# Two layers of a graph network on one core: index loads for four chunks in one DMA, and edges, seeds and results of stage two in pairs

## The chip, the cores and the metric

The kernel runs on one core of a Trainium2 chip. The metric is the device time of one launch in microseconds; the median of several runs is given, and beside it one execution that the hardware profiler recorded.

The engines are named as in the profile: PE (TensorE, matmul; PEld is its weight load), DVE (VectorE), ACT (ScalarE), POOL (GpSimd), SP (SyncE, which here only issues DMAs). SP and ACT issue plain DMAs, POOL issues the indirect ones, in which the rows to be fetched are given by a list of indices in SBUF. All of them run on the core's 16 DMA engines. A DMA adds 16 to its semaphore when it has landed.

## The reference

There are 3,125 nodes with 128 features, 53,125 edges (`src`, `dst`) sorted by `dst`, and 128 features for each edge. Cut to what matters:

```
h = relu(layernorm(x))
p = relu(h @ W_fs + b_fs)                       # 64 features
x = x + h @ W_gn + b_gn + segment_max(p[src], dst) @ W_gin + b_gin
h = relu(layernorm(x))
message = relu(h[dst] @ W1a + h[src] @ W1b + edge @ W1c + u[0] @ W1d + b1)
x = x + relu(h @ W2a + segment_sum(message, dst) @ W2b + u[0] @ W2c + b2)
```

Both layers reduce over the same sorted `dst`. In the second, each message needs one row of a table by `src` (gathered), one by `dst` (the same for a whole segment) and the edge's own product.

## The kernel before, in words

Edges are padded to 104 chunks of 512. `P` is 128, `CH` 512, `TPC` 4 (a chunk is four tiles of 128 edges), `TPG` 3, `RING` 4, `RING2` 8, `NCH` 104, `NCH1` 52.

**Before the stages** the node tables are made: `p_tab` in DRAM (64 features a node), later `b_tab` (128 features a node).

**Stage one** (52 steps, each with one chunk of the first and one of the second half of the edges): POOL's `gather1` fetches rows of `p_tab` with indirect DMAs of 128 rows (L531), six a step, or five in every fourth. The fourth tile isn't gathered: PE makes it by one-hot products (`make_rows`, L1279) and signals `row_made`, ACT copies it (`split_row`, L655), PE adds it into PSUM (L1311) and signals `rows_t`. DVE scans the running maximum of each segment (L941), PE turns it back, ACT stores it to `max_rows` (`store1`, L646). POOL's gather of step g waits for the load of its indices and for `rows_t` of step g-4, whose slot in `rows` it takes. Beside that SP writes zeros to `seed_rows` (`zero1`, L373), 512 KB a step.

**Between the stages** the maxima are fetched, the second norm and its products are made, `b_tab` is stored, and each segment's part by `dst` is scattered into `seed_rows` at the segment's first edge.

**Stage two** (104 chunks). For chunk c:
- SP (`feed2`) loads the chunk's edges into one of four slots (L463), then its seeds (L467), when `summed` shows that chunk c-4 has been summed; ahead of them, in the order of its queue, it loads the gather indices of chunk c (`pick2`, L454, 2 KB) into one of eight slots. The loads in order are therefore: indices c, edges c, seeds c, indices c+1, edges c+1, and so on, and indices c+1 go out behind the wait for chunk c-4.
- POOL (`gather2`, L577) waits for the indices and for `summed` of chunk c-8, and issues three indirect DMAs for an even chunk, four for an odd one. (The fourth tile of an even chunk is made by PE, `piece2`, L1444, half in each of two chunks, and copied by ACT, L721.)
- PE (`front2`) turns the seeds (L1401, signal `seeds_t`), multiplies the edges (L1406), adds the gathered rows (L1410; for an even chunk also L1415) and signals `summed`; then `spread2_src` (L1435), `piece2` (L1444, `piece_done`), and `back_2` of chunk c-1 (L1426, `back2`).
- DVE: `fill2` (L1095) spreads the seeds over the segment, `scan2` (L1117) of chunk c-1 sums the messages, `join2` (L1106) adds, `hots2` (L1134) makes the one-hots of the next chunk.
- ACT: relu (L703), copy of the turned sums into one of four slots of `back` (L710) and their store to `sum_rows` (L712), after a wait for the store that used the slot four chunks ago.

At the end POOL fetches each node's sum (L595, 25 indirect DMAs), PE multiplies, DVE adds, SP stores.

PE's order within a chunk is written out by hand:

```
def work2(i, k, last=False):
    front2(i, k)
    if k % SHARE == SHARE - 1 and not (last and k >= RING2 - 2 * SHARE):
        spread2_src(HOTS * i + k // SHARE + 1)
    if not (last and k >= RING2 - SHARE):
        piece2(i, k)
    if not (isinstance(i, int) and i == 0 and k == 0):
        back_2(i if k else i - 1, (k - 1) % RING2)
```

Of the kernel before, what the change touches and what calls it, by code (L numbers as in the profile page):

```python
# [22 lines left out]
P = 128  # L23
# [8 lines left out]
TPC = CH // P  # L32
RING = 4
RING2 = 8
# [5 lines left out]
TPG = TPC - 1  # L40
# [21 lines left out]
def gnn_program(nc, x, src1, src_hot1, src2, src_hot2, dst, edge_t, w_fs, b_fs, w_gn, b_gn, w_gin, b_gin, u, w1_t, b1,  # L62
# [6 lines left out]
    with ExitStack() as ctx:  # L69
# [122 lines left out]
        pick = sb("pick", [P, RING2, 2 * TPC], i32)  # L192
# [89 lines left out]
        pick1_loaded = sems("pick1_loaded", RING)  # L282
# [23 lines left out]
        pick2_loaded = sems("pick2_loaded", RING2)  # L306
        got2 = sems("got2_", RING2)
        edges_loaded = sems("edges_loaded", RING)
        seeds_loaded = sems("seeds_loaded", RING)
# [8 lines left out]
        stored2 = sems("stored2_", RING)  # L318
# [20 lines left out]
        def _(sp):  # L339
# [24 lines left out]
            def feed1(i, k):  # L364
                g = RING * i + k
                if not (isinstance(i, int) and i == 0):
                    sp.wait_ge(got1[k], 16 * gathers1(k, i))
                sp.dma_start(pick[:, k, 0:2 * TPG], src1[bass.ds(g, 1), :, :].rearrange("o p c -> (o p) c")
                             ).then_inc(pick1_loaded[k], 16)

            def zero1(i, k):
                g = RING * i + k
                sp.dma_start(seed_blocks[bass.ds(g, 1), :, :].rearrange("o p c -> (o p) c"), zeros[:, :]  # L373
                             ).then_inc(zeroed, 16)

            for k in range(RING):
                feed1(0, k)
# [30 lines left out]
            for k in range(RING):  # L408
                zero1(0, k)
# [4 lines left out]
            for k in range(RING):  # L414
                feed1(1, k)
                zero1(1, k)
# [5 lines left out]
            with sp.Fori(2, NCH1 // RING) as i:  # L422
                for k in range(RING):
                    feed1(i, k)
                    zero1(i, k)
# [21 lines left out]
            def pick2(i, k):  # L447
                c = RING2 * i + k
                if not isinstance(i, int):
                    each, more = gathers2(k)  # L450
                    sp.wait_ge(got2[k], 16 * (each * i + more))
                elif k < RING:
                    sp.wait_ge(got1[k], 16 * gathers1(k, NCH1 // RING))
                sp.dma_start(pick[:, k, 0:TPC], src2[bass.ds(c, 1), :, :].rearrange("o p c -> (o p) c")  # L454
                             ).then_inc(pick2_loaded[k], 16)

            def feed2(i, k):
                c, k4 = RING2 * i + k, k % RING
# [33 lines left out]
        def _(pool):  # L492
# [28 lines left out]
            def gather1(i, k):  # L521
# [1004 lines left out]
```

## Time and profile before

| | |
|---|---|
| median of 3 runs | 1406.23 us (1399.29 to 1421.12) |
| the profiled execution | 1408.24 us |
| its span | 1406.5 us |
| stage one | from about 60 to 570 us |
| stage two | from 654 us (first gather) to 1353 us (last rows added) |
| busy in the span | PE 978.8, DVE 806.6, POOL 728.4, ACT 228.4 us |

The span runs from the first to the last instruction of the profiled execution; times in the rows count from its start. Busy time of an engine doesn't contain its waits. Starts and durations are shown in microseconds; a wait is put down to the semaphore's sender where the profile finds one, and to "remote" or "issue" where it doesn't.

### The profile page before, as it was taken

How to read it: one execution, taken by the hardware profiler on the slowest of the kernel's cores; microseconds unless marked ns; L12 is line 12 of the kernel's file. 1: busy time of each engine (PE TensorE's matmuls, PEld its weight loads, DVE VectorE, ACT ScalarE, POOL GpSimd, SP SyncE). 2: the span in 40 equal slices, each digit the busy share in tenths (PEclk: the TensorE clock that was granted, in tenths of full speed). 3: DMA queues.
4: the chain of work that ended last, by engine and by line, in shares of the span. 5: the costliest groups of instructions: out<-in, count | busy, mean ns of one | idle time of the engine just before them, and what ended most of it. 6: DMA issues, size and time to landing. Idle time of an engine off the chain costs nothing. (4 is left out here: it accounts for less than half of the span.)

```text
span 1406.5 us, 21980 instructions
## 1 busy us (share of the span) xinstructions
PE 978.8 (70%) x7356; PEld 777.9 (55%) x7356; DVE 806.6 (57%) x1109; ACT 228.4 (16%) x431; POOL 728.4 (52%) x778
## 2 busy tenths in 40 slices
PE   7577777777767777352387769677788667677674
PEld 6466776676767767352254546355455444455453
DVE  6565656565656565344265657566566565566542
ACT  3001010101010101123021222122122211122111
POOL 5655555555555553637435455455555445445451
PEclk7698888888888889666689899799899898899886
DMA  5943233332323221236254455455455444555432
GB/s 116 263 147 105 91 102 93 96 99 92 102 90 105 91 89 44 73 124 215 75 159 153 137 160 179 128 168 165 147 178 172 144 151 144 150 160 159 144 100 61
DMA packets 132110, 181.79 MB, mean 129 GB/s; under 512 B 54077, under 2 KB 65206, under 8 KB 131950
## 3 DMA queue, kind: packets, MB, share of 16 engines
q1 hardware_dynamic: 85934, 102.61, 23.3%
q0 software_dynamic: 23680, 37.86, 11.3%
q10 hardware_dynamic: 22464, 40.90, 7.9%
q8 instruction: 19, 0.31, 0.1%
q14 instruction: 13, 0.11, 0.0%
HBM read 104.27 MB, written 77.05 MB: 129 GB/s over the span
## 5 line engine op out<-in xcount | busy, mean ns | idle before, releaser
L577 POOL DMA_INDIRECT rows<-b_tab,pick x365 | 346.2, 948 | 341.5 <-DMA pick<-in_src 166.8
L531 POOL DMA_INDIRECT rows<-p_tab,pick x300 | 296.6, 989 | 231.9 <-PE ps L1311 112.0
L1279 PE MATMUL ps<-same 128*128 128x192 bf16 x2600 | 281.0, 281 | 0.0
L1095 DVE TENSOR_TENSOR_SCAN fill<-same,fill,ps 128x512 f32<-128x512 f32 (+1 forms) x104 | 133.0, 1279 | 246.2 <-remote 197.4
L1279 PEld LDWEIGHTS ps<-same 128*128 128x128 bf16 x2600 | 263.5, 113 | 7.1
L1444 PE MATMUL ps<-place,p_out 128*128 128x384 bf16 x1275 | 232.8, 332 | 10.7 <-issue 10.6
L844 DVE TENSOR_TENSOR same<-ps,agg_t 128x6400 bf16<-128x6400 f16 x52 | 180.6, 3473 | 1.2 <-PE ps L1245 0.6
L941 DVE TENSOR_TENSOR_SCAN scan<-place,scan,ps 128x512 f32<-128x512 f32 (+1 forms) x52 | 66.6, 1280 | 191.9 <-PE ps L1311 191.9
L1426 PE MATMUL ps<-ident,scan 128*128 128x128 f32 x416 | 79.1, 319 | 138.3 <-DVE scan L1117 118.9
L1444 PEld LDWEIGHTS ps<-place,p_out 128*128 128x128 bf16 x1275 | 122.2, 100 | 85.7 <-issue 18.5
L1426 PEld LDWEIGHTS ps<-ident,scan 128*128 128x128 f32 x416 | 64.1, 208 | 160.5 <-DVE scan L1117 130.1
L1117 DVE TENSOR_TENSOR_SCAN scan<-same,scan,ps 128x512 f32<-128x512 f32 (+1 forms) x104 | 130.6, 1255 | 0.7 <-issue 0.7
L1406 PE MATMUL ps<-edges,w 128*128 128x512 f32 x208 | 123.1, 678 | 0.0
L655 ACT CAST row_parts<-ps 128x384 bf16<-128x384 f32 x52 | 24.9, 478 | 484.2 <-remote 453.8
L1311 PE MATMUL ps<-ident_bf,row_parts 128*128 128x128 bf16 x156 | 21.3, 258 | 115.2 <-ACT row_parts L655 115.2
L1134 DVE TENSOR_TENSOR p_out<-ps,agg_t 128x1536 bf16<-128x1536 f16 x102 | 100.4, 984 | 0.0
L703 ACT ACTIVATE ps<-msg 128x512 f32<-128x512 f32 x104 | 62.8, 604 | 201.1 <-DVE msg L1106 159.1
L1106 DVE TENSOR_TENSOR msg<-fill,ps 128x512 f32<-128x512 f32 x104 | 69.6, 669 | 32.3 <-remote 27.3
L1410 PEld LDWEIGHTS ps<-ident,rows 128*128 128x128 f32 x365 | 50.8, 152 | 66.1 <-issue 66.1
L1401 PE MATMUL ps<-ident,seeds 128*128 128x128 f32 x416 | 72.2, 303 | 20.1 <-DVE place L1165 20.1
L1311 PEld LDWEIGHTS ps<-ident_bf,row_parts 128*128 128x128 bf16 x156 | 10.6, 108 | 130.7 <-ACT row_parts L655 130.6
L710 ACT COPY back<-ps 128x512 f32<-128x512 f32 x104 | 60.8, 585 | 112.9 <-remote 94.9
(149 smaller groups left out, 986.3 us busy)
## 6 DMA issues: line engine op xcount, KB each, us to landing
seed_rows<-seeds SPq DMA_DIRECT2D x52, 512.0 KB
edges<-in_edge_t SPq DMA_DIRECT2D x104, 256.0 KB
seeds<-seed_rows SPq DMA_DIRECT2D x104, 256.0 KB
sum_rows<-back ACTq DMA_DIRECT2D x104, 256.0 KB
max_rows<-back ACTq DMA_DIRECT2D x52, 256.0 KB
rows<-b_tab,pick POOLq DMA_INDIRECT x365
same<-same_dram SPq DMA_DIRECT2D x6, 944.0 KB
rows<-p_tab,pick POOLq DMA_INDIRECT x300
```

What stands on the lines that cost most here:

```text
L531: nc.gpsimd.indirect_dma_start(out=rows[:, k, j, half * FE:(half + 1) * FE], out_offset=None, in_=p_tab[:, :], in_offset=bass.IndirectOffs ...
L577: nc.gpsimd.indirect_dma_start(out=rows[:, k, j, :], out_offset=None, in_=b_tab[:, :], in_offset=bass.IndirectOffsetOnAxis(ap=pick[:, k, j ...
L844: nc.vector.tensor_tensor(hot_src[:, k % 2, :, :, :], src_ps.unsqueeze(1).to_broadcast([P, NT, 2, P]), node_wide[:, :, :].unsqueeze(2).to_ ...
L1095: nc.vector.tensor_tensor_scan(fill[:, k % 2, :], same2[:, bass.ds(CH * c, CH)], bank[k % 2], fill[:, (k + 1) % 2, CH - 1:CH], ALU.mult, A ...
L1106: nc.vector.tensor_tensor(msg[:, k % 2, :], fill[:, k % 2, :], bank[2 + k % 2], ALU.add).then_inc(pre_ready, 1)
L1117: nc.vector.tensor_tensor_scan(scan[:, k % 2, :], same2[:, bass.ds(CH * c, CH)], bank[2 + k % 2], scan[:, (k + 1) % 2, CH - 1:CH], ALU.mul ...
L1134: nc.vector.tensor_tensor(hot_src2[:, g.start:g.stop, :], src_ps2.unsqueeze(1).to_broadcast([P, len(g), P]), node_wide[:, g.start:g.stop, ...
L1279: last = nc.tensor.matmul(row_ps[:, half * NSPLIT * FE:(half + 1) * NSPLIT * FE], hot_src[:, k % 2, t, half, :], parts[:, t, :], start=(t ...
L1401: last = nc.tensor.transpose(bank[k % 2][:, j::TPC], seeds[:, k4, j, :], ident[:, :])
L1406: nc.tensor.matmul(bank[2 + k % 2], w1[:, 2, :], edges[:, k4, :], start=True, stop=False)
L1426: last = nc.tensor.transpose(bank[4 + k % 2][:, j * P:(j + 1) * P], scan[:, k % 2, j::TPC], ident[:, :])
L1444: last = nc.tensor.matmul(row_ps2, hot_src2[:, t, :], b_parts[:, t, 0:NSPLIT * F], start=(t == 0), stop=(t == NT - 1))
```

## The change

- Stage one: two buffers of indices, each for four steps. SP loads four steps' indices by one DMA (12 KB), two such loads ahead at the start, and later one when the step that ends the buffer's last use has been gathered. POOL waits for indices at every fourth step.
- Stage one: the zeros for `seed_rows` go out in two DMAs of 1 MB per four steps in place of four of 512 KB.
- Stage two: two buffers of indices, each for four chunks, and one load (8 KB) for each. The load for chunks m to m+3 stands in SP's queue behind the edges and seeds of chunks m-4 and m-3, whose issue waits for `summed` of chunk m-7; it also waits until the buffer's last chunk has been gathered. POOL waits for indices at every fourth chunk.
- Stage two: edges of two chunks come by one DMA (512 KB), and so do the seeds; they go out when `summed` shows chunk c-3 summed, where c is the even chunk of the pair. PE waits on one semaphore for each pair of slots.
- Stage two: ACT copies each chunk as before but stores two chunks by one DMA, after the odd one, and waits for an earlier store only at even chunks.

The diff, without the hunks that only change the number of semaphores:

```
-        pick = sb("pick", [P, RING2, 2 * TPC], i32)
+        pick1 = sb("pick1", [P, 2, RING, 2 * TPG], i32)
+        pick2 = sb("pick2", [P, 2, RING, TPC], i32)
...
-            def feed1(i, k):
-                g = RING * i + k
-                if not (isinstance(i, int) and i == 0):
-                    sp.wait_ge(got1[k], 16 * gathers1(k, i))
-                sp.dma_start(pick[:, k, 0:2 * TPG], src1[bass.ds(g, 1), :, :].rearrange("o p c -> (o p) c")
-                             ).then_inc(pick1_loaded[k], 16)
-
-            def zero1(i, k):
-                g = RING * i + k
-                sp.dma_start(seed_blocks[bass.ds(g, 1), :, :].rearrange("o p c -> (o p) c"), zeros[:, :]
-                             ).then_inc(zeroed, 16)
-
-            for k in range(RING):
-                feed1(0, k)
+            def feed1(four, b, first=False):
+
+                if not first:
+                    sp.wait_ge(got1[RING - 1], 16 * gathers1(RING - 1, four - 1))
+                sp.dma_start(pick1[:, b, :, :], src1[bass.ds(RING * four, RING), :, :].rearrange("g p c -> p g c")
+                             ).then_inc(pick1_loaded[b], 16)
+
+            def zero1(four):
+
+                for k in range(0, RING, 2):
+                    sp.dma_start(seed_blocks[bass.ds(RING * four + k, 2), :, :].rearrange("g p c -> p g c"),
+                                 zeros[:, :].unsqueeze(1).to_broadcast([P, 2, zeros.shape[-1]])).then_inc(zeroed, 16)
+
+            def feed_picks2(pair, b, seen=None):
+
+                if seen is not None:
+                    each, more = gathers2((b + 1) * RING - 1)
+                    sp.wait_ge(got2[(b + 1) * RING - 1], 16 * (each * seen + more))
+                sp.dma_start(pick2[:, b, :, :], src2[bass.ds(RING * (2 * pair + b), RING), :, :].rearrange("g p c -> p g c")
+                             ).then_inc(pick2_loaded[b], 16)
+
+            for b in range(2):
+                feed1(b, b, first=True)
...
-            for k in range(RING):
-                zero1(0, k)
+            zero1(0)
...
-            for k in range(RING):
-                feed1(1, k)
-                zero1(1, k)
+            zero1(1)
+            for b in range(2):
+                feed_picks2(0, b)
...
-            with sp.Fori(2, NCH1 // RING) as i:
-                for k in range(RING):
-                    feed1(i, k)
-                    zero1(i, k)
+            with sp.Fori(1, NCH1 // RING // 2) as i:
+                for b in range(2):
+                    feed1(2 * i + b, b)
+                    zero1(2 * i + b)
+            feed1(NCH1 // RING - 1, 0)
+            zero1(NCH1 // RING - 1)
...
-            def pick2(i, k):
-                c = RING2 * i + k
-                if not isinstance(i, int):
-                    each, more = gathers2(k)
-                    sp.wait_ge(got2[k], 16 * (each * i + more))
-                elif k < RING:
-                    sp.wait_ge(got1[k], 16 * gathers1(k, NCH1 // RING))
-                sp.dma_start(pick[:, k, 0:TPC], src2[bass.ds(c, 1), :, :].rearrange("o p c -> (o p) c")
-                             ).then_inc(pick2_loaded[k], 16)
-
             def feed2(i, k):
                 c, k4 = RING2 * i + k, k % RING
-                if not isinstance(i, int):
-                    pick2(i, k)
-                if not isinstance(i, int) or k >= RING:
-                    sp.wait_ge(summed, c - RING + 1)
-                sp.dma_start(edges[:, k4, :], edge_t[bass.ds(c, 1), :, :].rearrange("o p c -> (o p) c")
-                             ).then_inc(edges_loaded[k4], 16)
-                if isinstance(i, int) and k == 0:
+                peeled = isinstance(i, int) and i == 0
+                if k == 2 and not peeled:
+                    feed_picks2(i, 1, seen=i)
+                if k == RING + 2 and not (isinstance(i, int) and i > 0):
+                    feed_picks2(i + 1, 0, seen=i + 1)
+                if k % 2:
+                    return
+                if not peeled or k >= RING:
+                    sp.wait_ge(summed, c - RING + 2)
+                sp.dma_start(edges[:, k4:k4 + 2, :], edge_t[bass.ds(c, 2), :, :].rearrange("o p c -> p o c")
+                             ).then_inc(edges_loaded[k4 // 2], 16)
+                if peeled and k == 0:
                     sp.wait_ge(seeded, 16 * NT)
-                sp.dma_start(seeds[:, k4, :, :].rearrange("p r f -> p (r f)"),
-                             seed_chunks[bass.ds(c, 1), :, :].rearrange("o p c -> (o p) c")
-                             ).then_inc(seeds_loaded[k4], 16)
-
-            for k in range(RING2):
-                pick2(0, k)
+                sp.dma_start(seeds[:, k4:k4 + 2, :, :].rearrange("p o r f -> p o (r f)"),
+                             seed_chunks[bass.ds(c, 2), :, :].rearrange("o p c -> p o c")
+                             ).then_inc(seeds_loaded[k4 // 2], 16)
+
             for k in range(RING2):
                 feed2(0, k)
-            with sp.Fori(1, NCH // RING2) as i:
+            with sp.Fori(1, NCH // RING2 - 1) as i:
                 for k in range(RING2):
                     feed2(i, k)
+            for k in range(RING2):
+                feed2(NCH // RING2 - 1, k)
...
-            def gather1(i, k):
-                g = RING * i + k
-                pool.wait_ge(pick1_loaded[k], 16 * i + 16)
-                if not isinstance(i, int):
+            def gather1(four, b, k, loads):
+                g = RING * four + k
+                first = isinstance(four, int)
+                if k == 0:
+                    pool.wait_ge(pick1_loaded[b], 16 * loads)
+                if not first:
                     pool.wait_ge(rows_t, g - RING + 1)
                 pool.sem_inc(turn, 1)
                 for j in range(TPG):
                     for half in range(2):
-                        if not isinstance(i, int) and (k, j, half) == (XK, XJ, 1):
+                        if not first and (k, j, half) == (XK, XJ, 1):
...
+                            in_offset=bass.IndirectOffsetOnAxis(ap=pick1[:, b, k, 2 * j + half:2 * j + half + 1], axis=0),
                         ).then_inc(got1[k], 16)
...
             for k in range(RING):
-                gather1(0, k)
-            with pool.Fori(1, NCH1 // RING) as i:
+                gather1(0, 0, k, 1)
+            with pool.Fori(0, NCH1 // RING // 2) as i:
                 for k in range(RING):
-                    gather1(i, k)
+                    gather1(2 * i + 1, 1, k, i + 1)
+                for k in range(RING):
+                    gather1(2 * i + 2, 0, k, i + 2)
...
             def gather2(i, k):
                 c = RING2 * i + k
-                pool.wait_ge(pick2_loaded[k], 16 * i + 16)
+                if k % RING == 0:
+                    pool.wait_ge(pick2_loaded[k // RING], 16 * i + 16)
                 if not isinstance(i, int):
                     pool.wait_ge(summed, c - RING2 + 1)
...
-                if not (isinstance(i, int) and c < RING):
-                    act.wait_ge(stored2[k4], 32 * i + 16 * (k // RING))
+                if k % 2 == 0 and not (isinstance(i, int) and c < RING):
+                    act.wait_ge(stored2[k4 // 2], 32 * i + 16 * (k // RING))
                 nc.scalar.copy(back[:, k4, :], bank[4 + k % 2]).then_inc(copied2, 1)
-                act.wait_ge(copied2, c + 1)
-                act.dma_start(sum_chunks[bass.ds(c, 1), :, :].rearrange("o p c -> (o p) c"), back[:, k4, :]
-                              ).then_inc(stored2[k4], 16)
+                if k % 2:
+                    act.wait_ge(copied2, c + 1)
+                    act.dma_start(sum_chunks[bass.ds(c - 1, 2), :, :].rearrange("o p c -> p o c"),
```

## Rows read from the trace of the kernel before

**Rows 1.** Busy time by stretch (columns: stretch, length, PE, PEld, DVE, ACT, POOL, clock, DMA, GB/s)

```profile
312.00:512.00 200.00, 149.66 (x1525) 140.67 (x1523) 121.74 (x138) 19.34 (x40) 112.64 (x114) 0.85 0.30 95
712.00:1304.00 592.00, 442.30 (x2559) 294.13 (x2558) 360.21 (x410) 123.37 (x226) 299.93 (x318) 0.89 0.52 156
```

**Rows 2.** Table of waits (columns: waiter, releaser, total us, times, longest)

```profile
DVE fill L1095 <- remote: 197.4, 28, 24.0
...
POOL rows L577 <- DMA pick<-in_src: 166.8, 31, 8.4
...
POOL rows L531 <- PE ps L1311: 112.0, 36, 7.4
```

**Rows 3.** Table of waits of SP's queue

```profile
SPq L368 <- DMA rows<-p_tab,pick: 388.1, 44, 9.4
SPq L463 <- remote: 263.7, 30, 25.0
```

**Rows 4.** Timeline of POOL in stage two (start, duration, what, idle before)

```profile
1136.32 0.94 POOL L577 DMA_INDIRECT rows<-b_tab,pick  x1 [6.17 <-DMA pick<-in_src]
...
1148.81 0.94 POOL L577 DMA_INDIRECT rows<-b_tab,pick  x1 [0.30 <-issue]
1156.51 0.94 POOL L577 DMA_INDIRECT rows<-b_tab,pick  x1 [6.76 <-PE ps L1415]
...
1168.02 0.94 POOL L577 DMA_INDIRECT rows<-b_tab,pick  x1 [0.30 <-issue]
```

**Rows 5.** Timeline of PE in stage two

```profile
1139.97 0.60 PE L1401 MATMUL ps<-ident,seeds 128*128 128x128 f32 x4
...
1151.83 1.13 PE L1426 MATMUL ps<-ident,scan 128*128 128x128 f32 x4 [7.80 <-issue]
```

**Rows 6.** Timeline of DVE in stage two

```profile
1149.32 1.28 DVE L1095 TENSOR_TENSOR_SCAN fill<-same,fill,ps 128x512 f32<-128x512 f32 x1 [8.80 <-remote]
...
1171.06 1.28 DVE L1095 TENSOR_TENSOR_SCAN fill<-same,fill,ps 128x512 f32<-128x512 f32 x1 [8.46 <-remote]
```

**Rows 7.** Timeline of SP in stage two

```profile
1152.23 0.33 SPq L463 DMA_DIRECT2D edges<-in_edge_t  x1
...
1153.23 0.33 SPq L454 DMA_DIRECT2D pick<-in_src  x1
1155.87 0.33 SPq L463 DMA_DIRECT2D edges<-in_edge_t  x1
...
1171.18 0.33 SPq L463 DMA_DIRECT2D edges<-in_edge_t  x1
...
1178.32 0.33 SPq L463 DMA_DIRECT2D edges<-in_edge_t  x1
```

**Rows 8.** Timeline of POOL in stage one

```profile
300.04 0.94 POOL L531 DMA_INDIRECT rows<-p_tab,pick  x1 [2.89 <-issue]
...
321.02 0.94 POOL L531 DMA_INDIRECT rows<-p_tab,pick  x1 [3.19 <-PE ps L1311]
```

**Rows 9.** Timeline of ACT in stage one

```profile
308.83 0.48 ACT L655 CAST row_parts<-ps 128x384 bf16<-128x384 f32 x1 [9.64 <-remote]
...
328.28 0.48 ACT L655 CAST row_parts<-ps 128x384 bf16<-128x384 f32 x1 [7.96 <-remote]
```

**Rows 10.** Timeline of SP at the start of stage two

```profile
696.20 0.33 SPq L463 DMA_DIRECT2D edges<-in_edge_t  x1
...
703.31 0.33 SPq L463 DMA_DIRECT2D edges<-in_edge_t  x1
...
712.56 0.34 SPq L463 DMA_DIRECT2D edges<-in_edge_t  x1
...
721.13 0.33 SPq L463 DMA_DIRECT2D edges<-in_edge_t  x1
```

**Rows 11.** Tile `rows` (min/median/max ns, first and last start us)

```profile
L1410 PE MATMUL ps<-ident,rows x365: 272/273/421, 669.5 to 1353.1; 128*128 128x128 f32 x183
```

**Rows 12.** Part 3 of the page: queue of SP (packets, MB, share)

```profile
q1 hardware_dynamic: 85934, 102.61, 23.3%
```

More of the change, by code:

```diff
@@ L281, in gnn_program @@
         zeroed = sem("zeroed")
-        pick1_loaded = sems("pick1_loaded", RING)
+        pick1_loaded = sems("pick1_loaded", 2)
         got1 = sems("got1_", RING)
@@ L305, in gnn_program @@
         seeded = sem("seeded")
-        pick2_loaded = sems("pick2_loaded", RING2)
+        pick2_loaded = sems("pick2_loaded", 2)
         got2 = sems("got2_", RING2)
-        edges_loaded = sems("edges_loaded", RING)
-        seeds_loaded = sems("seeds_loaded", RING)
+        edges_loaded = sems("edges_loaded", 2)
+        seeds_loaded = sems("seeds_loaded", 2)
         seeds_t = sem("seeds_t")
@@ L317, in gnn_program @@
         copied2 = sem("copied2")
-        stored2 = sems("stored2_", RING)
+        stored2 = sems("stored2_", 2)
         agg2_turned = sem("agg2_turned")
@@ L532, in gather1 @@
                             out=rows[:, k, j, half * FE:(half + 1) * FE], out_offset=None, in_=p_tab[:, :],
-                            in_offset=bass.IndirectOffsetOnAxis(ap=pick[:, k, 2 * j + half:2 * j + half + 1], axis=0),
+                            in_offset=bass.IndirectOffsetOnAxis(ap=pick1[:, b, k, 2 * j + half:2 * j + half + 1], axis=0),
                         ).then_inc(got1[k], 16)
             for k in range(RING):
-                gather1(0, k)
-            with pool.Fori(1, NCH1 // RING) as i:
+                gather1(0, 0, k, 1)
+            with pool.Fori(0, NCH1 // RING // 2) as i:
                 for k in range(RING):
-                    gather1(i, k)
+                    gather1(2 * i + 1, 1, k, i + 1)
+                for k in range(RING):
+                    gather1(2 * i + 2, 0, k, i + 2)
             pool.wait_ge(rows_known, 1)
@@ L554, in _ @@
                     ).then_inc(agg_got[ORDER[q]], 16)
-            pool.wait_ge(zeroed, 16 * NCH1)
+            pool.wait_ge(zeroed, 16 * (NCH1 // 2))
             for q, g in enumerate(MID_GROUPS):
@@ L578, in gather2 @@
                         out=rows[:, k, j, :], out_offset=None, in_=b_tab[:, :],
-                        in_offset=bass.IndirectOffsetOnAxis(ap=pick[:, k, j:j + 1], axis=0),
+                        in_offset=bass.IndirectOffsetOnAxis(ap=pick2[:, k // RING, k % RING, j:j + 1], axis=0),
                     ).then_inc(got2[k], 16)
@@ L707, in store2 @@
                 act.wait_ge(back2, c + 1)
-                if not (isinstance(i, int) and c < RING):
-                    act.wait_ge(stored2[k4], 32 * i + 16 * (k // RING))
+                if k % 2 == 0 and not (isinstance(i, int) and c < RING):
+                    act.wait_ge(stored2[k4 // 2], 32 * i + 16 * (k // RING))
                 nc.scalar.copy(back[:, k4, :], bank[4 + k % 2]).then_inc(copied2, 1)
-                act.wait_ge(copied2, c + 1)
-                act.dma_start(sum_chunks[bass.ds(c, 1), :, :].rearrange("o p c -> (o p) c"), back[:, k4, :]
-                              ).then_inc(stored2[k4], 16)
+                if k % 2:
+                    act.wait_ge(copied2, c + 1)
+                    act.dma_start(sum_chunks[bass.ds(c - 1, 2), :, :].rearrange("o p c -> p o c"),
+                                  back[:, k4 - 1:k4 + 1, :]).then_inc(stored2[k4 // 2], 16)
             def split_row2(i, k):
@@ L746, in _ @@
             store2(NCH // RING2 - 1, RING2 - 1)
-            for k in range(RING):
-                act.wait_ge(stored2[k], 16 * (NCH // RING))
-                act.sem_inc(copied2, 1)
+            for s in range(2):
+                act.wait_ge(stored2[s], 16 * (NCH // RING))
+                act.sem_inc(copied2, 2)
             for q, g in enumerate(GROUPS):
@@ L1396, in front2 @@
                 hot = k % SHARE == 0 and not (peeled and k == 0)
-                pe.wait_ge(seeds_loaded[k4], 32 * i + 16 * (k // RING) + 16)
+                pe.wait_ge(seeds_loaded[k4 // 2], 32 * i + 16 * (k // RING) + 16)
                 if not peeled or k >= 2:
@@ L1402, in front2 @@
                 last.then_inc(seeds_t, 1)
-                pe.wait_ge(edges_loaded[k4], 32 * i + 16 * (k // RING) + 16)
+                pe.wait_ge(edges_loaded[k4 // 2], 32 * i + 16 * (k // RING) + 16)
                 if not peeled or k >= 2:
```

## The prediction

> **What bounds the kernel now.** I read the busy times first. In a steady piece of stage one and one of stage two no engine is busy all the time: PE 150 of 200 us and 442 of 592 us, POOL 113 and 300, and the DMA engines are busy for 0.30 and 0.52 of it [rows 1]. So something waits in turns, and the table of waits is next. In stage two POOL loses 166.8 us to the small index loads, and DVE's `fill2` loses 197.4 us in 28 waits, 7 us each, to a releaser that the view calls "remote", which on a one-core program means that the named engine had long been done [rows 2]. The queue's own waits say the same of SP: 263.7 us at L463, where it waits for `summed` [rows 3].
>
> Then the timeline, engine by engine. POOL issues 11 gathers without a pause from 1136.32, and 10 from 1156.51 [rows 4]. PE has turned the seeds of chunk 71 by 1140.6 (start 1139.97, 0.60 us) and the trace shows it idle for 7.8 us until 1151.83 [rows 5]. DVE's `fill2(71)` needs nothing but those transposes and its own last scan, yet starts at 1149.32; `fill2(74)` starts at 1171.06 after 8.46 us [rows 6]. SP passes the `summed` of chunk 71 only at 1152.23 [rows 7]. So what PE signals is not seen while POOL works through a long run of gathers, and everybody resumes when the run is done. How long the run holds is regular: 11 gathers, 1136.32 to 1152.23, are 15.9 us, 1.45 each; 10 gathers, 1156.51 to 1171.06, are 14.6, 1.45 each [rows 4, 6, 7]. Stage one has the same figure: six gathers 300.04 to 308.83 (8.8 us), five 321.02 to 328.28 (7.3 us), where ACT's L655 waits for PE's `row_made` [rows 8, 9]. I take as the rule of this kernel: **a run of n gathers holds PE's signals back until n x 1.45 us after its start**, except that those of its first three us pass and a few leak later (`fill2(71)` 2.9 us before `summed(71)`). Why the chip does so the trace doesn't tell; the rest needs only that it does.
>
> Without a hold stage two takes 4.3 us a chunk (SP's L463 at 712.56 and 721.13, two chunks) [rows 10]. From 696.20 to the last transposes at 1353.1 there are 102 chunks [rows 10, 11]: 6.44 us each. The missing 2.1 us are the holds.
>
> **What sets the length of a run** is how much POOL has been allowed when it starts. Now SP loads the indices of chunk c+1 right behind the edges of chunk c, so behind `summed(c-4)`: POOL is granted one chunk (3 or 4 gathers) each time PE sums one. Runs are of 3, 7, 10 or 11 gathers.
>
> **The change, part by part.** *Indices of stage two in fours.* The wait before chunks m to m+3 (m a multiple of 4) is for one load, which SP issues behind the pair of edges and seeds that waits for `summed(m-7)`. POOL had been stopped for want of it since the end of the last block; the row buffers of m to m+2 are free by then or within 3 us, and that of m+3 soon after, so POOL then issues **all 14 gathers of the four chunks in one run**: 14 x 1.45 = 20.3 us. Now the period of a block:
> - The run itself: 20.3 us. In it PE's chain gets through `summed` of the chunk it had begun and, at the end, of one more.
> - From there to the `summed` that triggers the next load. If nothing leaked, the chain fill, scan, transposes back, front must run: 7.1 us, twice over (1171.18 to 1178.32, 696.20 to 703.31) [rows 7, 10]. If the seeds' signal leaked some us early, 3.6 us (1152.23 to 1155.87) [rows 7]. If the sum itself leaked early, 0, for the next one is then ready at the end.
> - From the trigger to POOL's first gather: now 4.3 us (1152.23 to 1156.51) [rows 4, 7]. The load will stand behind two chunks' edges and seeds in place of one's, 0.52 MB more; SP's queue moved 102.61 MB in 23.3% of the span, 313 GB/s [rows 12], so 1.7 us more: 6.0 us.
>
> Sum: 20.3 + 3.6 + 6.0 = **29.9 us per block of four**; the ends are 26.3 (leak of the sum) and 33.4 (no leak). I take the middle, for its row is the one of the longest runs that I show, 11 gathers. 29.9 / 4 is 7.5 us a chunk against 6.44.
>
> The time line: the first eight chunks' gathers are one long run in either kernel, and its hold ends at 696.20 [rows 10]. The next load is triggered there, so POOL starts block 8 at 702.2. Twenty-three periods later block 100, the last, starts: 702.2 + 23 x 29.9 = 1389.9. In it `summed(97)` comes at 29.9 - 6.0 = 23.9, and six chunks more follow without gathers in the way, 6 x 4.3 = 25.8: 1439.6. Before it is 1353.1 + 0.3 [rows 11]. **+86 us**. With 26.3 it is 1353, or 0; with 33.4 it is 1524, +170. What follows (the 25 gathers of `agg2` and the last products) hangs on the last chunks in either kernel and keeps its length.
>
> *Indices of stage one in fours:* 0. POOL's wait there is for PE [rows 2], one chunk at a time, and each run stays at 5 or 6 gathers, as each chunk still waits for its `rows_t`. SP sits 388.1 us in its wait for the gathers' landing before it loads the next indices [rows 3], so neither its issues nor its waits are on the path; now it loads a block ahead. If POOL did come to wait, runs would become 23 gathers, as in stage two; the load is issued four chunks ahead, 40 us, so I exclude it.
>
> *Zeros in two writes of 1 MB per block:* 0. They now go out together, 2 MB or 6.7 us at the same 313 GB/s, beside one chunk's gathers, which PE wants three chunks (30 us) later. The cover gone would cost at most those 6.7 us for 13 blocks, 87 us.
>
> *Edges and seeds in pairs:* 0. They are issued when `summed(c-3)` is seen, two chunks (8.6 us) before PE wants them. Issue to landing is under 3.3 us for the index load behind one chunk's edges and seeds (1153.23 to 1156.51) [rows 4, 7], so the pair lands by 0.4 + 3.3 + 1.7 = 5.4 us. If that cover went, PE would wait at each of 52 pairs; it has 3 us in hand, more at a slower pace.
>
> *Stores in pairs:* 0. ACT's copy of an even chunk waits for a store issued three chunks earlier, 12.9 us at the free pace, and issues on ACT halve. The waits on fewer semaphores and the fewer issues of SP and ACT are gains of engines that are idle: 0, at most a few us below.
>
> One rule of the notes bears on this sum. The run is priced at 1.45 us a gather by when its waiters resume; gathers start every 1.25 us (1136.32 to 1148.81, ten steps) [rows 4]. The Trainium skill (Perfetto Trace Analysis, GPSIMD Engine Instruction) says to time GpSimd instructions by start-to-start spacing and not by their reported duration. By that rule a run of 14 would be 17.5 us, the period 27.1 and the change +19 us; the trace speaks for 1.45, as in four runs of four lengths nobody resumed after n x 1.25.
>
> **The rivals.**
> 1. *Batching pays* (faster). POOL's 166.8 us of waits for indices vanish, it may run up to eight chunks ahead, and follows PE one chunk at a time in short runs, its own work becoming the bound: 3.5 x 1.45 = 5.1 us a chunk for 95 chunks instead of 6.44, -127 us: 1279. It decides if the load for the next block lands before POOL has used up the last one. For it: the buffers do allow it. Against: the load waits for `summed(m-7)`, and while a run holds the sums back it can't be issued. The Trainium skill (DMA: Bandwidth & Descriptors, Rules for kernel authors) is on this rival's side: it says to coalesce small transfers, since under 64 KB one mostly pays overhead; an index load here is 2 KB.
> 2. *Even.* Signals leak more in a run of 20 us than in one of 16, or what holds them depends on something that the change takes away, so the period is near 26.3: 1353, no change, 1406.
> 3. *Full hold* (much slower). The run begins 6 us after the trigger, so PE's next signals fall later into the run than now and none leaks: 33.4, 1406 + 170 = 1576.
> 4. *The pairs come late:* up to 3 us for each of 52 pairs on top. The holds give it cover; I count it to 3.
>
> **How the numbers follow.** Chances: forecast 0.48, batching pays 0.15, even 0.22, full hold 0.15. The profiled execution took 1408.24 us with a span of 1406.5, and the median of the runs is 1406.23, so the sum is 1406.5 + 86 = 1493 in span and the same for the median: **1493 us**. The three runs before spread from 1399 to 1421, so about 2% (28 us) is what can be told from no change; 28 us is a period of 27.5. Range for 8 in 10: it must reach the even case with a little spread, 1380, and half of the full hold, 1565. Slower by over 2%: 0.48 + 0.15 = 0.63; within 2%: 0.21; faster 0.16.
>
> **What would show it.** In the profile after, stage two's gathers should stand in runs of 14 about 30 us apart, starts of POOL 6 us behind an issue of SP's edges; the waits of POOL L577 for the index load should be some 23 of 12 us (29.9 less 14 x 1.25), longer and fewer; DVE's fill should lose more to late signals, near 300 us; and stage one should end at the same time within 3 us. Runs of 3 or 4 gathers with 5 us a chunk would show rival 1. I am wrong if signals pass inside long runs, or if the hold is bound to the number of gathers in a chunk and not to the run's length.

## The result, and the profile after

| | before | changed |
|---|---|---|
| median of 10 runs each | 1406.16 us (1388.46 to 1421.12) | 1517.11 us (1508.7 to 1535.4) |
| span of the profiled execution | 1406.5 us | 1521.9 us |

The ratio is 1.083, with a 95% interval of 1.078 to 1.088: slower, by 111 us against the 86 forecast.

The same two stretches as in [rows 1], in the changed kernel. In stage one the busy times agree within 0.2 us (PE 149.7 in both, POOL 112.5 for 112.6), the clock is 0.85 in both, and the DMA share is 0.29 for 0.30. In stage two every engine is busy for less of the same 592 us, PE 394 against 442, and the granted clock is 0.81 against 0.89.

```profile
312.00:512.00 200.00, 149.71 (x1546) 141.63 (x1545) 121.80 (x140) 19.34 (x40) 112.47 (x114) 0.85 0.29 89
712.00:1304.00 592.00, 394.47 (x2138) 257.44 (x2139) 302.02 (x342) 103.90 (x192) 247.72 (x263) 0.81 0.42 130
```

The table of waits after, to be laid beside [rows 2, 3] (L1107 is `fill2`, L588 and L539 are the gathers of stage two and one, L469 the edges, L369 stage one's index load).

```profile
DVE fill L1107 <- remote: 312.2, 26, 23.9
POOL rows L588 <- DMA pick<-in_src: 292.6, 21, 16.8
...
POOL rows L539 <- PE ps L1323: 146.2, 48, 7.4
...
POOL rows L539 <- issue: 76.5, 251, 0.3
```

```profile
SPq L469 <- PE ps L1422: 509.6, 32, 23.6
SPq L369 <- DMA rows<-p_tab,pick: 375.6, 10, 38.8
SPq L469 <- remote: 106.6, 5, 40.5
```

POOL's waits for indices were to become fewer with batching. They did (31 to 21), and yet rose from 166.8 to 292.6 us. The late signals to `fill2` rose from 197.4 to 312.2 us. The two sums overlap in time, so they are not to be added. Stage one only looks different: POOL's wait for PE rose there from 112.0 to 146.2 us, but what stands under "issue" fell by as much (111.0 before, 76.5 now), and together they are 223.0 and 222.7 us.

One block of four chunks in the timeline shows both. POOL (start, duration, what, idle before):

```profile
1101.85 0.94 POOL L588 DMA_INDIRECT rows<-b_tab,pick  x1 [12.43 <-DMA pick<-in_src]
...
1118.08 0.94 POOL L588 DMA_INDIRECT rows<-b_tab,pick  x1 [0.30 <-issue]
1135.38 0.94 POOL L588 DMA_INDIRECT rows<-b_tab,pick  x1 [16.35 <-DMA pick<-in_src]
```

DVE's `fill2` in the same block:

```profile
1121.90 1.28 DVE L1107 TENSOR_TENSOR_SCAN fill<-same,fill,ps 128x512 f32<-128x512 f32 x1 [14.79 <-remote]
...
1126.59 1.28 DVE L1107 TENSOR_TENSOR_SCAN fill<-same,fill,ps 128x512 f32<-128x512 f32 x1 [0.67 <-PE ps L1413]
```

PE: the transposes of seeds for that `fill2` (L1413), then the transposes back (L1438), which need the scan behind it:

```profile
1102.01 0.63 PE L1438 MATMUL ps<-ident,scan 128*128 128x128 f32 x4
...
1106.38 0.63 PE L1438 MATMUL ps<-ident,scan 128*128 128x128 f32 x4
1106.85 0.60 PE L1413 MATMUL ps<-ident,seeds 128*128 128x128 f32 x4
...
1124.48 1.12 PE L1438 MATMUL ps<-ident,scan 128*128 128x128 f32 x4 [10.36 <-DVE scan L1129]
...
1131.83 0.63 PE L1438 MATMUL ps<-ident,scan 128*128 128x128 f32 x4
```

SP:

```profile
1129.19 0.37 SPq L469 DMA_DIRECT2D edges<-in_edge_t  x1
...
1130.39 0.37 SPq L383 DMA_DIRECT2D pick<-in_src  x1
```

POOL issues 14 gathers from 1101.85 without a pause. PE has turned the seeds by 1107.45, but `fill2`, which waits only for these and for its own last one, starts at 1121.90, 20.05 us after the run began, which is 14 x 1.43. A second `fill2` and its sum follow, SP sees that at 1129.19 and sends edges, seeds and indices, and POOL starts 6.2 us later. All 24 blocks have such a run of 14, though in some a signal passes before its end (the last section has the times): the run starts at 697.23 for the first and 1416.32 for the last, 23 periods of **31.27 us**.

What the end looks like (compare [rows 11]):

```profile
L1422 PE MATMUL ps<-ident,rows x365: 272/273/421, 664.3 to 1464.6; 128*128 128x128 f32 x183
```

### The profile page after: what moved, and what is told of

It is laid out like the page before. It is cut to its first block and busy times, and to the rows that moved or that the text cites. A ratio compares the mean times of both kernels' runs of the same rounds, so it can differ in the third digit from the quotient of the medians.

```text
span 1521.9 us, 21044 instructions
## 1 busy us (share of the span) xinstructions
PE 1005.3 (66%) x7356; PEld 791.4 (52%) x7356; DVE 806.9 (53%) x1109; ACT 227.4 (15%) x431; POOL 728.5 (48%) x778
## 3 DMA queue, kind: packets, MB, share of 16 engines
q0 software_dynamic: 23680, 37.86, 10.6%
## 5 line engine op out<-in xcount | busy, mean ns | idle before, releaser
L588 POOL DMA_INDIRECT rows<-b_tab,pick x365 | 346.2, 949 | 439.3 <-DMA pick<-in_src 292.6
L539 POOL DMA_INDIRECT rows<-p_tab,pick x300 | 296.5, 988 | 228.5 <-PE ps L1323 146.2
L1107 DVE TENSOR_TENSOR_SCAN fill<-same,fill,ps 128x512 f32<-128x512 f32 (+1 forms) x104 | 133.0, 1279 | 363.5 <-remote 312.2
L1456 PE MATMUL ps<-place,p_out 128*128 128x384 bf16 x1275 | 256.2, 357 | 8.6 <-issue 8.6
L1438 PE MATMUL ps<-ident,scan 128*128 128x128 f32 x416 | 78.0, 317 | 167.6 <-DVE scan L1129 132.9
L1456 PEld LDWEIGHTS ps<-place,p_out 128*128 128x128 bf16 x1275 | 130.7, 106 | 97.5 <-issue 37.7
L1438 PEld LDWEIGHTS ps<-ident,scan 128*128 128x128 f32 x416 | 65.9, 208 | 186.4 <-issue 122.5
L1323 PE MATMUL ps<-ident_bf,row_parts 128*128 128x128 bf16 x156 | 21.4, 258 | 122.3 <-ACT row_parts L666 122.3
L1413 PE MATMUL ps<-ident,seeds 128*128 128x128 f32 x416 | 73.0, 305 | 20.7 <-DVE place L1177 20.7
L1427 PE MATMUL ps<-ident_bf,row_parts 128*128 128x128 bf16 x153 | 18.4, 233 | 90.0 <-issue 66.1
```

Source lines behind the costliest of these rows:

```text
L539: nc.gpsimd.indirect_dma_start(out=rows[:, k, j, half * FE:(half + 1) * FE], out_offset=None, in_=p_tab[:, :], in_offset=bass.IndirectOffs ...
L588: nc.gpsimd.indirect_dma_start(out=rows[:, k, j, :], out_offset=None, in_=b_tab[:, :], in_offset=bass.IndirectOffsetOnAxis(ap=pick2[:, k / ...
L1107: nc.vector.tensor_tensor_scan(fill[:, k % 2, :], same2[:, bass.ds(CH * c, CH)], bank[k % 2], fill[:, (k + 1) % 2, CH - 1:CH], ALU.mult, A ...
L1413: last = nc.tensor.transpose(bank[k % 2][:, j::TPC], seeds[:, k4, j, :], ident[:, :])
L1438: last = nc.tensor.transpose(bank[4 + k % 2][:, j * P:(j + 1) * P], scan[:, k % 2, j::TPC], ident[:, :])
L1456: last = nc.tensor.matmul(row_ps2, hot_src2[:, t, :], b_parts[:, t, 0:NSPLIT * F], start=(t == 0), stop=(t == NT - 1))
```

## The experiments

The runs' lengths below are counted in POOL's timeline: gathers with less than a microsecond between them. The ratios are given with their 95% intervals; most rest on four runs of the edited kernel. Four batches ran, each with runs of the kernel before on its own chip (medians 1379.47, 1403.36, 1405.68 and 1407.81 us), so kernels are compared by their ratios to it.

### Batch 1: where the slow-down is, and what takes it away

**Only the index loads of stage two in fours**, in the kernel before (`feed_picks2` as in the change):

```
-                if not isinstance(i, int):
-                    pick2(i, k)
+                if k == 2 and not peeled:
+                    feed_picks2(i, 1, seen=i)
+                if k == RING + 2 and not (isinstance(i, int) and i > 0):
+                    feed_picks2(i + 1, 0, seen=i + 1)
```

> The kernel before with one part of the change: stage two's gather indices for four chunks by one load, which stands behind the edges of chunk m-3, so behind summed(m-7). Stage one, the zeros, the edges, seeds and results stay as before, one chunk each. Theory (a run of n gathers holds PE's signals until about n x 1.45 us after its start, and a block of four is one run of 14): nearly all of the 111 us is here. The index load has 1 or 2 us less data ahead of it than in the changed kernel, so the period may be 29 to 31 us in place of 31.3, or now and then split in 10 and 4: 1450 to 1510 us. Rival 'the pairs do it' (edges and seeds of two chunks come late, or their stores): 1406 us, no change.

Measured: 1515.6 us, ratio 1.103 (1.093 to 1.114), 24 runs of 14 gathers, one for each block behind the first eight chunks, from 682.9 to 1406.2, 31.4 us apart. The 1450 to 1510 us that were expected are 1.03 to 1.07 of 1406, so it came out slower than that. In 23 of the 24 blocks a late `fill2` goes on 19.8 to 20.1 us after the run's start. Its wait for `fill2`'s signal:

```profile
DVE fill L1099 <- remote: 321.0, 26, 23.4
```

**The change without that part:** everything changed, but stage two's indices one chunk at a time (`feed_pick2` loads one chunk's, as `pick2` before).

```
-                if k == 2 and not peeled:
-                    feed_picks2(i, 1, seen=i)
-                if k == RING + 2 and not (isinstance(i, int) and i > 0):
-                    feed_picks2(i + 1, 0, seen=i + 1)
+                if not peeled:
+                    feed_pick2(i, k)
```

> The changed kernel, but with stage two's gather indices loaded chunk by chunk, in SP's order between the pairs of edges and seeds; all else of the change stays. POOL is now granted two chunks at a time, when a pair's wait has passed. Theory: runs of 7 gathers and some of 14, so between the two kernels, 1410 to 1490 us. Rival 'the pairs do it': 1517 us, as the changed kernel.

Measured: 1365.63 us, ratio 0.988 (0.983 to 0.994). So the whole slow-down lies in one of the five parts, and the others together gain 1.2%, which I had put at 0. Its gathers stand in 40 runs of 7 and only three of 14, where the kernel before has 18 runs of 10 or more: sums are now asked for in pairs, and so index loads go out in pairs. The waits of `fill2` are no smaller, though, so where the 1.2% comes from isn't shown:

```profile
DVE fill L1104 <- remote: 206.9, 44, 23.9
POOL rows L585 <- DMA pick<-in_src: 153.3, 25, 23.3
```

**Shorter runs by a stricter permission.** The changed kernel with its loads untouched, but POOL may gather chunk c only when c-5 is summed, in place of c-8. This *adds* a wait.

```
-                    pool.wait_ge(summed, c - RING2 + 1)
+                    pool.wait_ge(summed, c - 4)
```

> The changed kernel with one number different: POOL gathers chunk c only when chunk c-5 has been summed (before and after: c-8). The indices are long there when that happens, so POOL is granted one chunk at a time and may run ahead less. Theory: runs of 3, 4 or 7 gathers, short holds, about 5.6 us a chunk in place of 7.7: about 1320 us, faster than both kernels. Rival 'run-ahead' (gathers that come too late or too slowly are what PE waits for): less run-ahead can only cost, 1517 us or more. Rival 'the pairs do it': 1517 us.

Measured: 1309.04 us, ratio 0.951 (0.941 to 0.961), 12% below the changed kernel by the ratios. Runs are of 3, 4 and 7, with one of 10. Its wait, and stage two from 720 to 1220 us, in which PE is busy for 0.82 of the time (0.75 in the stretch of [rows 1]):

```profile
DVE fill L1107 <- remote: 154.4, 36, 23.5
```

```profile
720.00:1220.00 500.00, 412.37 (x2430) 274.70 (x2429) 342.89 (x391) 117.10 (x219) 288.59 (x306) 0.93 0.57 177
```

**Earlier loads.** The changed kernel, each load of four chunks' indices one block earlier in SP's queue (behind the sum of m-11, not m-7):

```
-                if k == 2 and not peeled:
-                    feed_picks2(i, 1, seen=i)
+                if k == 2 and not (isinstance(i, int) and i > 0):
+                    feed_picks2(i + 1, 0, seen=i + 1)
                 if k == RING + 2 and not (isinstance(i, int) and i > 0):
-                    feed_picks2(i + 1, 0, seen=i + 1)
+                    feed_picks2(i + 1, 1, seen=i + 1)
```

> The changed kernel with each load of four chunks' indices issued one block (four chunks) earlier in SP's queue, behind summed(m-11), as soon as its buffer is free; POOL's permission to run eight chunks ahead stays. So POOL no longer stops for indices and is granted chunks one at a time by the sums. Theory: runs of 3 to 7 and about 5.7 us a chunk: about 1330 us. Rival 'the pairs do it': 1517 us. Rival 'the wait for indices as such costs' (without any hold): POOL's own work bounds, 5.1 us a chunk, 1280 us.

Measured: 1302.0 us, ratio 0.946 (0.936 to 0.956); 30 runs of 7, 28 of 3 or 4, one of 10. Both edits turn the loss into a gain over the kernel before, one by adding a wait and one by removing one. In both the runs are short, and one of 7 ends its hold at half the time of one of 14:

```profile
1147.38 0.94 POOL L588 DMA_INDIRECT rows<-b_tab,pick  x1 [1.80 <-PE ps L1427]
...
1155.28 0.94 POOL L588 DMA_INDIRECT rows<-b_tab,pick  x1 [0.30 <-issue]
```

```profile
1153.22 0.60 PE L1413 MATMUL ps<-ident,seeds 128*128 128x128 f32 x4
```

```profile
1157.48 1.28 DVE L1107 TENSOR_TENSOR_SCAN fill<-same,fill,ps 128x512 f32<-128x512 f32 x1 [4.00 <-remote]
```

`fill2` goes on 10.10 us after the run of 7 began, with the seeds turned 3.66 us before. Of its 29 waits of over 1.5 us for seeds that PE had already turned, counted behind runs of 7, 24 end 10.0 to 10.2 us after the run's start (25 of 29 in the kernel with the added wait). So the hold goes by the run: 7 x 1.44, and 14 x 1.43 in the changed kernel.

The two edits share one thing more: in both tables of waits POOL no longer waits for an index load at all. The kernel with single index loads kept those waits (153.3 us) at runs of 7 and gained 1.2% only. How the 5% divides between the shorter runs and the load's way from SP to POOL, 6.6 us of each block's 31.3 in the changed kernel, is not separated.

### Batch 2: is it the data, and is it the first run or stage one too

**Half the bytes.** Each gather of stage two fetches rows of 64 numbers in place of 128, and the other half of the tile stays zero. The same indices now count half-rows of the table, so what comes is other data, and the kernel leaves the right `src` term out.

```
-                        out=rows[:, k, j, :], out_offset=None, in_=b_tab[:, :],
+                        out=rows[:, k, j, 0:FE], out_offset=None, in_=b_half[:, :],
```

> The changed kernel, where each gather of stage two fetches rows of 64 numbers in place of 128 (half of each row of rows keeps zeros, so the sums are of other data); same number of gathers, same waits, half the bytes. Theory (what holds PE's signals is POOL's work on each indirect DMA, not the data that it moves): as the changed kernel, 1.07 to 1.09 times the kernel before, runs of 14 that hold 20 us. Rival 'traffic' (the DMA engines' writes or the landings hold the signals): a hold nearer to 10 or 15 us a run, so 100 us or more less, 1.01 or below.

Measured: ratio 1.084 (1.073 to 1.094), the changed kernel's 1.083 again, with 24 runs of 14. POOL's queue moved 25.90 MB in place of 37.86:

```profile
q0 software_dynamic: 23680, 25.90, 8.5%
```

The bytes of the gathers aren't what costs.

**Fewer gathers.** The changed kernel, one gather of each chunk left out (that tile's rows stay zero), so runs of 10:

```
-            return (TPC - 1, int(k == 0)) if k % SHARE == 0 else (TPC, 0)
+            return (TPC - 2, int(k == 0)) if k % SHARE == 0 else (TPC - 1, 0)
```

> The changed kernel with one gather of each chunk of stage two left out (two or three in place of three or four; the first tile of each chunk keeps zeros). A block of four chunks is a run of 10 in place of 14. Theory: the hold and so the period get 4 x 1.45 = 5.8 us shorter, 31.3 to 25.5 us, over 24 blocks 139 us, 0.98 times the kernel before. Rival (the period is set by the loads, their latency or the pairs): no change, 1.08.

Measured: 1405.06 us, ratio 1.006 (1.003 to 1.010), from 1.083: about 108 us less, where 139 were expected. POOL's waits for index loads are longer than in the changed kernel (321.5 us for 292.6), so the time doesn't go with them. Behind the runs of 10, 18 of `fill2`'s 23 late waits end 14.3 to 14.5 us after the start, 10 x 1.44. Runs of 10 start every 27.1 us (714.8 to 1310.5, 22 periods). Four gathers fewer shorten the hold by 5.7 us (4 x 1.43), the period by only 4.2: SP's trigger now comes 6.5 us behind the hold's end (20.8 us after the start, mean of 22), against 4.65, as PE has as many chunks to sum in less time. The hold is the larger part, not all of it.

**The first eight chunks too.** The permission of batch 1 also for the first round, whose gathers are one run of 29:

```
-                if not isinstance(i, int):
-                    pool.wait_ge(summed, c - RING2 + 1)
+                if not isinstance(i, int) or c >= 5:
+                    pool.wait_ge(summed, c - 4)
```

> The kernel with POOL's permission at c-5, and now in the first eight chunks too: chunks 5 to 7 wait as the rest do. Theory: the first long run ends 11 gathers (16 us) earlier and with it the hold of the first chunks, so 10 to 18 us less than with the permission at c-5 alone: 0.935 to 0.945 times the kernel before. Rival 'run-ahead': no gain, 0.951.

Measured: 1323.7 us, ratio 0.948 (0.941 to 0.956) against 0.951 without it: nothing that can be told. The first run is 22 gathers long now, and the gain that was expected of that, 10 to 18 us, does not show.

**Stage one's runs of six in halves**, on top of the last:

```
+                        if not first and (j, half) == (1, 1):
+                            pool.wait_ge(row_made, g - 2)
+                            pool.sem_inc(turn, 1)
```

> As e7, and in stage one POOL stops in the middle of a step's run of six gathers (after three) until PE's row_made of the step it is making has been seen. In stage one that signal, ready 4.7 us after POOL's start, is seen only at 8.7 us, when the run of six ends. Theory: the run splits into two of three, row_made passes between them, the step falls from 10.1 us to about 9.4, which is POOL's own work (6 x 1.45 + 0.7): 52 steps, 30 us less, 0.915 to 0.925 times the kernel before. Rival (stage one is bound by PE's own products, and the wait that is added costs): 0 to 30 us more than e7.

Measured: 1317.34 us, ratio 0.945 (0.937 to 0.953), 0.5% below the last, within the intervals. The edit did not do what it was to do: POOL's timeline shows the six gathers still 1.25 us apart (idle 0.30), for `row_made` of g-2 had been given before the run. It says nothing on halved runs. But it shows something of the hold, below.

### Batch 3: does it add up, and does it help the kernel before

**Early loads and the stricter permission together**, the latter as c-5 and as c-4 (`pool.wait_ge(summed, c - 4)` and `c - 3`):

> The changed kernel with both of the last two edits: each load of four chunks' indices one block earlier, and POOL's gathers of chunk c released by the sum of chunk c-5 in place of c-8. Theory (what costs is the length of a run, and either edit alone already cuts nearly all runs to 7 or fewer gathers): little is left to take away together. The three runs of 14 (or 13) that each of the two had should go, some 3 x 8 us at most: ratio to the kernel before 0.93 to 0.95, against 0.951 and 0.946 for each alone. Rival (POOL's waits for the loads are a cost of their own beside the runs' length): the edits add up, 0.90 to 0.92.

> As the first kernel of this batch, but POOL's gathers of chunk c wait for the sum of chunk c-4. Theory: runs are of 3 or 4 gathers only (4.4 to 5.8 us of hold each), with 4 chunks of lead, which at 4.3 us a chunk is 17 us, more than the gathers need: same as the first kernel within 1%, or up to 1% faster. Rival (lead matters more than run length): rows come late and PE waits for them, slower than the first kernel by over 2%.

Measured: 0.952 (0.944 to 0.961) and 0.949 (0.940 to 0.958). Neither is below either edit alone, so they don't add up. (The runs of 14 that the first expectation gives to either edit alone are in neither trace, by the count used here.) That doesn't rule out a cost of POOL's waits for index loads, as neither edit alone had left any. With a lead of four chunks rows don't come late either.

**The stricter permission in the kernel before:** one line, as in batch 1.

> The kernel before with one edit: POOL's gathers of chunk c wait for the sum of chunk c-5 in place of c-8; indices, edges, seeds and results go one chunk a DMA as in the kernel before. If the length of runs is what costs, and not the number of DMAs, this gets most of what the changed kernel gets by the same edit: runs of 10 and 11 become 3, 4 and 7, ratio 0.94 to 0.97. Rival (few large DMAs are the source of the gain, once POOL isn't late): no change, 0.99 to 1.01. Since the indices of a chunk are loaded behind the sum of c-5 already in the kernel before, a third outcome is possible: the edit adds no wait that the loads did not already make, and the ratio is 1.00 with the runs unchanged.

Measured: 1404.47 us, ratio 1.006 (0.996 to 1.015). The third outcome: 14 runs of 10 or 11 are left (17 before), and POOL's waits for the indices stay (166.8 before):

```profile
DVE fill L1095 <- remote: 193.3, 29, 23.9
POOL rows L577 <- DMA pick<-in_src: 158.7, 29, 8.2
```

A permission that is as late as the load behind it changes nothing: the load goes out on the same sum and takes 4.3 us more [rows 4, 7], in which the next sums pass; that they do is read from the runs' length, not shown one by one.

### Batch 4: is batching needed at all

**Early loads in the kernel before**, everything still one chunk a DMA:

```
-                if not isinstance(i, int):
-                    pick2(i, k)
+                if k < RING and not peeled:
+                    pick2(i, k + RING)
+                if k >= RING and not (isinstance(i, int) and i > 0):
+                    pick2(i + 1, k - RING)
```

> The kernel before, everything still one chunk a DMA, but the index load of chunk c+4 stands in SP's queue where that of chunk c stood (behind the sum of chunk c-5, ahead of the edges of chunk c), so that it comes four chunks earlier. Theory (nothing but the moment at which POOL gets its permission counts, and the number of DMAs doesn't): POOL's waits for index loads in stage two vanish, its gathers follow PE's sums at once in runs of mostly 3 to 7, and the kernel comes within 2% of the changed kernel with early loads (0.946): 0.945 to 0.97. Rival (loading four chunks' indices at once is itself worth the 5%): 0.99 to 1.01, with runs of 10 and 11 as before.

Measured: 1335.35 us, ratio 0.948 (0.940 to 0.955): the same as the changed kernel with early loads (0.946). Runs are of 3 (22), 4 (22) and 7 (23), and the wait for the index load is 8.0 us in the table, from 166.8 [rows 2]. The number of DMAs is worth nothing that can be told here; the moment of the load, which sets both the runs' length and POOL's wait, is worth 5%.

```profile
DVE fill L1100 <- remote: 148.1, 27, 28.0
```

```profile
720.00:1220.00 500.00, 415.00 (x2432) 276.33 (x2430) 342.05 (x390) 117.24 (x217) 284.85 (x302) 0.93 0.59 176
```

## Why the prediction was right, step by step

- **Runs of 14:** right, 24 of 24. Start-to-start spacing times 14, 17.5 us, is what GpSimd itself needs; in the block shown the waiters resumed after 20.05, and so in ten of the 23 blocks. In the others a signal passed earlier, the leaks of the prediction's cases.
- **The period:** 31.27 us against 29.9. By its three terms, as means of 23 blocks: the run 20.05 (14 x 1.43) for 20.3; from there to the trigger 24.70 - 20.05 = 4.65 for 3.6; trigger to POOL's start 6.57 (median 6.22) for 6.0. The middle term is the one most mis-sized, 4.65 for 3.6, and the trigger to the start is 0.6 longer. I took one of three cases for all blocks; all three occur. SP's trigger stands 20.3 to 20.4 us after the run's start in three blocks (the sum had leaked), 22.9 to 23.7 in five (the seeds' signal had), and 24.2 to 27.6 in fifteen, most of which had no useful leak, as in the block shown, where it is 27.34.
- **The pairs' bytes:** predicted 1.7 us more from trigger to start. With the edges and seeds alone (first experiment) it is 4.93 us, in the changed kernel 6.57: 1.6 more. But there the trigger stands 1.8 us later (26.52), so the period is nearly the same, 31.4.
- **The sum:** the first block starts at 697.2 (predicted 702.2, -5.0, as the first gather of stage two is 5.1 us earlier, at 648.27), 23 periods are 1.37 us longer each (+31.5), and from the last start to the last sum it is 48.6 us for 49.7 (-1.1): 1464.9 against 1439.6. The tail behind it, which was to keep its length, has 57.0 us for 53.1 (+3.9). That gives +115.4 of span.
- **Stage one, zeros:** its last gather starts at 544.3, 548.3 before. Predicted was an end within 3 us; it is 4 us earlier.
- **Edges, seeds and stores in pairs, and all of stage one:** put at 0, measured with the indices left single as -1.2% (0.6 to 1.7), 16 us. That term was wrong, small as it is. I had looked only at whether the pairs arrive in time, and they change the runs as well; whether the gain comes from that is not shown.
- **The signs:** of POOL's waits for the index load 21 of 13.9 us stand in the table, for some 23 of 12; `fill2` loses 312 us for "near 300"; the runs are 31.3 us apart for about 30.
- **Rival 1, batching pays,** named the right place to decide it: whether the load lands before POOL has used up the last one. Put one block earlier it does, and its 1279 us, or 0.909, came out as 0.946. Rivals 2 and 3 were the two outer cases of the middle term; each holds for some blocks. Rival 4 has no sign: the period of the first experiment, without pairs, is 31.4.
- **The rule to coalesce small transfers** (the Trainium skill, DMA: Bandwidth & Descriptors, Rules for kernel authors): the 1.2% may be on its side, though its source isn't shown; against it stand the 10.3% of the first experiment, and the last experiment, in which single loads of 2 KB do as well as loads of four chunks.

## What to carry to other kernels

Before batching a load that gives another engine its permission to work, ask not only whether the data come in time, but how much work the permission releases in one piece, and what that piece holds up. Here a wait added (c-5 for c-8) and a wait removed (earlier loads) gained the same 5%: both let the gathers follow the sums in runs of 3 to 7, and both took the index load out of POOL's way. Move a small load earlier before making it larger: that alone was the whole gain.

## What the runs showed of the hardware

**Signals come back at fixed steps, most of them.** The first `fill2` that ends the hold starts 20.0 to 20.2 us after the run's start in ten of the 23 blocks, and 15.8, 17.1 or 18.6 us after it in eight, where a signal leaked: 14, 11, 12 and 13 times 1.43. The other five, at 10.8, 11.5, 16.5 and twice 17.9, fit these steps less well. Runs of 7 and 10 end their hold at 7 and 10 steps (batches 1 and 2). With half the bytes ten late `fill2` go on at 20.0 to 20.2 us as well. Why is open; I only know that neither the bytes (fifth experiment) nor the number of loads (last one) is it.

**PE itself can be seen to stall in such steps.** In the kernel with the added wait in stage one, while POOL issues six gathers from 340.75, PE's one-hot products of one step (all 50 are in the trace) stop three times for 0.8 to 1.1 us, and start again 1.44 and 1.46 us apart:

```profile
342.70 2.88 PE L1294 MATMUL ps<-same 128*128 128x192 bf16 x33
346.42 0.32 PE L1294 MATMUL ps<-same 128*128 128x192 bf16 x2 [0.83 <-issue]
347.86 0.33 PE L1294 MATMUL ps<-same 128*128 128x192 bf16 x2 [1.12 <-issue]
349.32 2.24 PE L1294 MATMUL ps<-same 128*128 128x192 bf16 x13 [1.13 <-issue]
```

In this kernel stage one has 68 such stops of over 0.5 us within a step's products, each while POOL gathers; two other kernels have three each, and the other eleven none. So in this kernel PE itself is held too, and not only its signals. That both have one cause is a guess from the spacing, and why it shows here and hardly in others wasn't settled.

**The hold costs clock as well.** Around the block shown, by stretches (columns as in [rows 1]):

```profile
1102.00:1109.00 7.00, 6.64 (x43) 4.55 (x41) 4.92 (x7) 1.19 (x2) 5.48 (x6) 1.00 0.68 189
1112.00:1124.00 12.00, 2.12 (x15) 1.08 (x12) 2.10 (x2) 0.83 (x2) 5.50 (x6) 0.70 0.15 38
1124.40:1129.00 4.60, 4.52 (x16) 3.31 (x17) 3.93 (x5) 1.19 (x2) 0.00 (x0) 0.50 0.30 114
```

PE was busy at the full 2.4 GHz, then for 2.1 of 12 us, and restarts at 0.50, which is 1.2 GHz: its four transposes take 1.12 us for 0.63, and the round from transposes back to transposes back 7.35 us (1124.48 to 1131.83) for 4.37 (1102.01 to 1106.38). The transposes back behind the first late `fill2` take 1.12 or 1.13 us in 19 of the 23 blocks, and it is so in the kernel before too ([rows 5] has 1.13 us). Over stage two the granted clock is 0.81 in the changed kernel, 0.89 before and 0.93 with early loads, so shorter runs may pay twice; how much of the 5% is the clock's share wasn't separated.
